# Router logits from the raw rows: centred gate weights and a scale by the reciprocal deviation

### What is the reference?

```python
def _layernorm(x, axis=-1, eps=1e-05):
    m = jnp.mean(x, axis=axis, keepdims=True)
    v = jnp.var(x, axis=axis, keepdims=True)
    return (x - m) / jnp.sqrt(v + eps)
...
    def _L0_ffn_ref(x, Wg, bg, W1, b1, W2, b2):
        xf = x.reshape(-1, d)
        score = jax.nn.softmax(xf @ Wg + bg, axis=-1)      # Wg: 128 x 16
        gate = jnp.max(score, axis=-1)
        idx = jnp.argmax(score, axis=-1)
        ...
        buf = jnp.zeros((n_exp, cap, d), x.dtype).at[idx, safe_pos].add(...)
        h = jax.nn.relu(jnp.einsum('ecd,edh->ech', buf, W1) + b1[:, None, :])
        y = jnp.einsum('ech,ehd->ecd', h, W2) + b2[:, None, :]
        out = y[idx, safe_pos] * gate[:, None]
...
    x = x + _L0_attn_a_ref(_layernorm(x), ...)
    x = x + _L0_ffn_ref(_layernorm(x), ...)
    x = x + _L0_attn_b_ref(_layernorm(x), ...)
    x = x + _L0_ffn_ref(_layernorm(x), ...)
```

### What does the change do?

The gate weights get a centred copy `gate_c`, from which the mean over the 128 features is taken out: in the tables' block one product with a matrix of 1/128 makes the column means and a subtraction removes them. The router transposes the raw rows as soon as they are ready, multiplies them with `gate_c`, and scales the product by each row's reciprocal deviation before the bias is added. The normalised copy and the instructions that wrote it are gone, on ScalarE in the mixer's block and on VectorE in the recurrence; the one-hot has one more VectorE instruction and a wait for the kept deviation. The statistics are still formed, because the rows carry them to the experts. The mixer's first block takes its semaphores from the allocator, and they are cleared by GpSimd before the mixer's output block.

```diff
-    def dve_norm(self, dve, r, par):
+    def dve_stats(self, dve, r, par):
         nc, n, R = self.nc, self.n, self.R[:, par]
         steps = row_stats_steps(n)
-        if self.scalar_norm and not (isinstance(r, int) and r == 0):
-            dve.wait_ge(self.xn, r)
         ch = Chain(dve, self.stats, r * steps)
         row_stats(nc, ch, lambda j: R[:, j, 0:D], n, self.st, self.sm)
         assert ch.n == steps
-        if not self.scalar_norm:
-            for j in range(n):
-                last = nc.vector.tensor_scalar(self.XN[:, j, :], R[:, j, 0:D], self.sm[:, 0, j:j + 1], self.sm[:, 1, j:j + 1],
-                                               ALU.subtract, ALU.mult)
-            last.then_inc(self.xn, 1)
         nc.vector.tensor_copy(R[:, :, C_MEAN], self.sm[:, 0, :])
-        nc.vector.tensor_copy(R[:, :, C_RSTD], self.sm[:, 1, :])
+        nc.vector.tensor_copy(R[:, :, C_RSTD], self.sm[:, 1, :]).then_inc(self.kept, 1)
...
-    def pe_transpose(self, pe, r):
-        pe.wait_ge(self.xn, r + 1)
+    def pe_transpose(self, pe, r, par):
+        pe.wait_ge(self.rows_ready, r + 1)
         for j in range(self.n):
-            last = pe.transpose(self.pT[:, P * j:P * j + P], self.XN[:, j, :], self.t["ident"][:])
+            last = pe.transpose(self.pT[:, P * j:P * j + P], self.R[:, par, j, 0:D], self.t["ident"][:])
         last.then_inc(self.xt_ps, 1)
...
-            last = pe.matmul(self.pL[:, j, :], self.XNT[:, P * j:P * j + P], self.w["gate"][:], start=True, stop=True)
+            last = pe.matmul(self.pL[:, j, :], self.RT[:, P * j:P * j + P], self.w["gate_c"][:], start=True, stop=True)
...
-    def act_norm(self, act, r, par):
-        act.wait_ge(self.stats, (r + 1) * row_stats_steps(self.n))
-        act.wait_ge(self.xt_ps, r + 1)
-        for j in range(self.n):
-            last = act.activation(self.XN[:, j, :], self.R[:, par, j, 0:D], ACT.Identity,
-                                  scale=self.sm[:, 1, j:j + 1], bias=self.sm[:, 2, j:j + 1])
-        last.then_inc(self.xn, 1)
...
+    def dve_onehot(self, dve, r, par):
...
         dve.wait_ge(self.lg_ps, r + 1)
-        ch.link(nc.vector.tensor_tensor(lg[:, 0], self.pL, wide(self.w["gate_b"][:]), ALU.add))
+        dve.wait_ge(self.kept, r + 1)
+        ch.link(nc.vector.tensor_tensor(lg[:, 0], self.pL, tall(self.R[:, par, :, C_RSTD]), ALU.mult))
+        ch.link(nc.vector.tensor_tensor(lg[:, 0], lg[:, 0], wide(self.w["gate_b"][:]), ALU.add))
...
@@ build_mixer_out
+        nc.clear_and_free_semaphores(keep["used"])
...
@@ build_tables
+            pool.memset(share[:], 1.0 / D).then_inc(share_set, 1)
...
             nc.vector.tensor_copy(t["tri16"][:], tri[:])
+            dve.wait_ge(mean_ps, 1)
+            nc.vector.tensor_tensor(g["gate_c"][:], g["gate"][:], p_mean[:], ALU.subtract)
+
+        @block.tensor
+        def _(pe):
+            pe.wait_ge(landed, 64)
+            pe.wait_ge(share_set, 1)
+            pe.matmul(p_mean[:], share[:], g["gate"][:], start=True, stop=True).then_inc(mean_ps, 1)
```

More of the change, by code:

```diff
@@ L163, with __init__ @@
 class Router:
-    def __init__(self, nc, ctx, n, bufs, R, w, slots, tables, pT, pL, pC, scalar_norm):
-        self.scalar_norm = scalar_norm
+    def __init__(self, nc, ctx, n, bufs, R, rows_ready, w, slots, tables, pT, pL, pC):
+        self.rows_ready = rows_ready
         sb = lambda name, shape, d=F32: ctx.enter_context(nc.sbuf_tensor(f"{name}{n}", shape, d))
@@ L176, in __init__ @@
         self.pD = pC[:, 256:256 + NE]
-        self.XN = sb("r_xn", [P, n, D])
-        self.XNT = sb("r_xnt", [P, n * P])
+        self.RT = sb("r_rt", [P, n * P])
         self.st = sb("r_st", [P, n, 6])
@@ L184, in __init__ @@
         self.idx = sb("r_idx", [P, bufs, n], I32)
-        self.stats, self.xn, self.xt_ps, self.xt, self.lg_ps, self.small, self.onehot, self.expin, self.exped, \
+        self.stats, self.kept, self.xt_ps, self.xt, self.lg_ps, self.small, self.onehot, self.expin, self.exped, \
             self.count_ps, self.done = (sem("r_" + x) for x in (
-                "stats", "xn", "xt_ps", "xt", "lg_ps", "small", "onehot", "expin", "exped", "count_ps", "done"))
+                "stats", "kept", "xt_ps", "xt", "lg_ps", "small", "onehot", "expin", "exped", "count_ps", "done"))
         self.sent, self.rows_free = sem("r_sent"), sem("r_rows_free")
-    STEPS2 = 5
+    STEPS2 = 6
     STEPS3 = 8
@@ L225, in pe_logits @@
         for j in range(self.n):
-            last = pe.matmul(self.pL[:, j, :], self.XNT[:, P * j:P * j + P], self.w["gate"][:], start=True, stop=True)
+            last = pe.matmul(self.pL[:, j, :], self.RT[:, P * j:P * j + P], self.w["gate_c"][:], start=True, stop=True)
         last.then_inc(self.lg_ps, 1)
-    def act_norm(self, act, r, par):
-        act.wait_ge(self.stats, (r + 1) * row_stats_steps(self.n))
-        act.wait_ge(self.xt_ps, r + 1)
-        for j in range(self.n):
-            last = act.activation(self.XN[:, j, :], self.R[:, par, j, 0:D], ACT.Identity,
-                                  scale=self.sm[:, 1, j:j + 1], bias=self.sm[:, 2, j:j + 1])
-        last.then_inc(self.xn, 1)
     def act_transposed(self, act, r):
         act.wait_ge(self.xt_ps, r + 2)
-        act.activation(self.XNT[:], self.pT[:], ACT.Copy).then_inc(self.xt, 1)
-    def dve_onehot(self, dve, r):
+        act.activation(self.RT[:], self.pT[:], ACT.Copy).then_inc(self.xt, 1)
+    def dve_onehot(self, dve, r, par):
         nc, n, t = self.nc, self.n, self.t
@@ L335, in build_mixer_out @@
         u_landed, stored = ([sem(f"o_{x}{k}") for k in range(BUFS)] for x in ("u_landed", "stored"))
-        rt = Router(nc, ctx, TB, BUFS, R, keep["gatew"], scr["slots1"], keep["tables"], pX, pS, pC, True)
+        rt = Router(nc, ctx, TB, BUFS, R, rows_ready, keep["gatew"], scr["slots1"], keep["tables"], pX, pS, pC)
+        nc.clear_and_free_semaphores(keep["used"])
         block = ctx.enter_context(nc.Block())
@@ L404, in step @@
                     copy_y(b + 1)
-                rt.act_norm(act, b, k)
                 if not first:
@@ L427, in step @@
                 if not first:
-                    rt.pe_transpose(pe, b - 1)
+                    rt.pe_transpose(pe, b - 1, before(k))
                 if not last:
@@ L439, in _ @@
             batches(pe, step)
-            rt.pe_transpose(pe, B - 1)
+            rt.pe_transpose(pe, B - 1, (B - 1) % BUFS)
             rt.pe_logits(pe, B - 1)
@@ L464, in step @@
                 dve.wait_ge(rows_ready, b + 1)
-                rt.dve_norm(dve, b, k)
+                rt.dve_stats(dve, b, k)
                 if not first:
-                    rt.dve_onehot(dve, b - 1)
+                    rt.dve_onehot(dve, b - 1, before(k))
                 if not last:
@@ L474, in _ @@
             batches(dve, step)
-            rt.dve_onehot(dve, B - 1)
+            rt.dve_onehot(dve, B - 1, (B - 1) % BUFS)
             rt.dve_slots(dve, B - 1, (B - 1) % BUFS)
@@ L516, in build_mixer, with sem1 @@
             ps1 = lambda n, s: c1.enter_context(nc.psum_tensor(n, s, F32))
-            sem1 = lambda n: c1.enter_context(nc.semaphore(n))
+            keep["used"] = []
+            def sem1(n):
+                keep["used"].append(nc.alloc_semaphore(name=n))
+                return keep["used"][-1]
             fscale = sb1("fscale", [P, 4])
@@ L1262, in build @@
                   "tri16": sb("t_tri", [P, P], BF16), "ones16": sb("t_ones", [P, P], BF16)}
-        gatew = {"gate": sb("gate_w", [P, NE]), "gate_b": sb("gate_b", [P, NE])}
+        gatew = {"gate": sb("gate_w", [P, NE]), "gate_c": sb("gate_c", [P, NE]), "gate_b": sb("gate_b", [P, NE])}
         keep = {"ident": ident, "cols": cols, "tables": tables, "gatew": gatew}
@@ L1285, in build_tables @@
         empty = keep["empty"]
+        share = ctx.enter_context(nc.sbuf_tensor("share", [P, P], F32))
+        p_mean = ctx.enter_context(nc.psum_tensor("p_mean", [P, NE], F32))
+        share_set, mean_ps = (ctx.enter_context(nc.semaphore("tb_" + n)) for n in ("share_set", "mean_ps"))
         landed = ctx.enter_context(nc.semaphore("tb_landed"))
@@ L1336, in build_recurrent @@
         x_landed, r_landed, stored = ([sem(n + "0"), sem(n + "1")] for n in ("x_landed", "r_landed", "stored"))
-        rt = Router(nc, ctx, CT, 2, R, keep["gatew"], slots, keep["tables"], pX, pS, pS, False)
+        rt = Router(nc, ctx, CT, 2, R, rows_ready, keep["gatew"], slots, keep["tables"], pX, pS, pS)
         block = ctx.enter_context(nc.Block())
@@ L1471, in step @@
                                 pe.wait_ge(xtl, c + 2)
-                            rt.pe_transpose(pe, c - 2)
+                            rt.pe_transpose(pe, c - 2, par)
                         elif m == 2:
@@ L1491, in _ @@
             chunks(pe, step)
-            rt.pe_transpose(pe, NC - 2)
+            rt.pe_transpose(pe, NC - 2, 0)
             down(NC - 1, range(EC - 1))
@@ L1497, in _ @@
             transpose_out(NC - 1)
-            rt.pe_transpose(pe, NC - 1)
```

(9 more changed lines are left out.)

### Where does the old version spend its time?

How to read it: one execution, slowest core, us unless ns; L and a number is a source line. 1 busy time by engine, 2 the same in 40 slices (tenths; PEclk the granted TensorE clock), 3 DMA queues, 4 the chain that set the end, 5 groups by cost and what they waited for, 6 DMA issues and landing times. The chain is left out here.

```text
span 1399.5 us, 21591 instructions
## 1 busy us (share of the span) xinstructions
PE 1009.2 (72%) x6313; PEld 791.6 (57%) x6313; DVE 1012.7 (72%) x2822; ACT 687.6 (49%) x1125; POOL 484.9 (35%) x379
## 2 busy tenths in 40 slices
PE   4445436664665199916999999999999999707993
PEld 1123216564565177714877777777777777605772
DVE  5988967554997289834677777888777776637993
ACT  3366541003332099924555555555555555208993
POOL 0364460002566327770112222222222222320776
PEclk9676657776665599967999999999999999858997
DMA  2176908983331343411001100000000000015330
GB/s 67 38 143 125 194 0 154 198 144 94 92 91 58 106 148 104 163 35 46 8 16 31 31 24 22 20 27 26 26 26 26 27 19 19 20 47 187 100 96 31
DMA packets 121393, 98.88 MB, mean 71 GB/s; under 512 B 8385, under 2 KB 108558, under 8 KB 121352
## 3 DMA queue, kind: packets, MB, share of 16 engines
q1 hardware_dynamic: 112220, 85.96, 25.3%
q0 software_dynamic: 8192, 11.90, 2.7%
q10 hardware_dynamic: 940, 0.54, 0.1%
HBM read 69.05 MB, written 34.47 MB: 74 GB/s over the span
## 5 line engine op out<-in xcount | busy, mean ns | idle before, releaser
L1398 POOL TENSOR_TENSOR b_sf<-b_h,b_sk 128x512 f32<-128x512 f32 x64 | 82.4, 1287 | 405.4 <-DVE b_h L1621 384.1
L1413 PE MATMUL b_pZ<-b_xih,b_Wz_high 128*128 128x512 f32 x256 | 101.9, 398 | 11.2 <-DVE b_xil L1595 11.2
L1075 POOL DMA_INDIRECT x<-e_o,e_token x64 | 85.4, 1334 | 67.1 <-DVE e_o L1221 46.8
L1599 DVE TENSOR_TENSOR b_sl<-b_sf,b_sh 128x512 fp32r<-128x512 f32 x64 | 43.9, 686 | 83.3 <-ACT b_sh L1522 81.9
L1413 PE MATMUL b_pH<-b_xih,b_Wh_high 128*128 128x512 f32 x256 | 103.7, 405 | 0.4
L1413 PE MATMUL b_pZ<-b_xih,b_Wz_low 128*128 128x512 f32 x256 | 100.4, 392 | 0.0
L1413 PE MATMUL b_pZ<-b_xil,b_Wz_high 128*128 128x512 f32 x256 | 100.3, 392 | 0.0
L947 PE MATMUL pY<-VG,toep 128*128 128x64 f16 (+4 forms) x1920 | 68.3, 202 | 44.0 <-DVE VG L932 36.5
L1413 PE MATMUL b_pH<-b_xih,b_Wh_low 128*128 128x512 f32 x256 | 99.8, 390 | 0.0
L1413 PE MATMUL b_pH<-b_xil,b_Wh_high 128*128 128x512 f32 x256 | 99.8, 390 | 0.0
L1212 DVE TENSOR_TENSOR e_htl<-e_hf,e_hth 128x512 fp32r<-128x512 f32 x128 | 85.9, 689 | 18.5 <-ACT e_hth L1161 18.3
(11 more groups left out here) (241 smaller groups left out, 3002.3 us busy)
## 6 DMA issues: line engine op xcount, KB each, us to landing
toep<-filt_rows SPq DMA_DIRECT2D x16, 1408.0 KB, 16.7
slots<-empty SPq DMA_DIRECT2D x2, 4224.0 KB, 34.4
e_w1f<-in_L_ffn_W SPq DMA_DIRECT2D x32, 256.0 KB, 3.1
e_w2f<-in_L_ffn_W SPq DMA_DIRECT2D x32, 256.0 KB, 2.8
e_rows<-slots SPq DMA_DIRECT2D x2, 3696.0 KB, 15.3
U<-in_L_attn_a_u SPq DMA_DIRECT2D x8, 512.0 KB, 4.1
o_u<-in_L_attn_a_u SPq DMA_DIRECT2D x8, 512.0 KB, 5.0
x<-o_rows SPq DMA_DIRECT2D x8, 512.0 KB, 3.7
```

The lines of the kernel that those rows point to most:

```text
L1075: pool.indirect_dma_start(out=out, out_offset=bass.IndirectOffsetOnAxis(ap=token[:, par, j:j + 1], axis=0), in_=O[:, par, j, :], in_offset ...
L1398: pool.tensor_tensor(SF[:, m, :], H[:, par, m, :], SK[:, par, m, :], ALU.add).then_inc(s_done, 1)
L1413: last = pe.matmul(dst, w[i], x[j], start=start and n == 0, stop=stop and n == len(PARTS) - 1)
L1599: nc.vector.tensor_tensor(S[1][:, m, :], SF[:, m, :], f32(S[0][:, m, :]), ALU.subtract).then_inc(sl, 1)
```

### What were the times without the change?

| | |
|---|---|
| time, median of 3 runs | 1394.77 us (1392.09 to 1397.13) |
| profiled execution, span | 1399.5 us |
| TensorE busy | 1009.2 us, 72% |
| VectorE busy | 1012.7 us, 72% |
| ScalarE busy | 687.6 us, 49% |
| GpSimd busy | 484.9 us, 35% |
| mixer output with first router, 325 to 475 us | TensorE 78.8, VectorE 108.3, GpSimd 78.5 of 150 us |
| a part of the recurrence, 640 to 1100 us | TensorE 431.4, VectorE 344.2, ScalarE 247.6 of 460 us |

### What was expected?

TensorE was taken to set the recurrence's pace, waiting for VectorE in nearly every chunk. Terms -10 - 1 - 4.3 + 2.5 + 2 gave about -11 us: 1384 us, range 1375 to 1392.

### Did it help?

The kernel now needs 1.8% less time.

The changed kernel takes 1369.72 us (median of 4, 1368.04 to 1370.54) against 1394.99 us before (median of 4, 1392.09 to 1397.13): ratio 0.982, 95% interval 0.9802 to 0.9838, so about 25 us less. The profiled execution has a span of 1368.5 us against 1399.5.

The account below looks back on a forecast made before the run.

Parts of the forecast that it names:

- the sum -10 - 1 - 4.3 + 2.5 + 2: Whole kernel: b_xil waits, b_sl waits, last chunk, mixer output, then tables with semaphores; about -11 us.
- Copy in the recurrence: Recurrence: without VectorE's 1.12 us normalised copy, b_xil comes about 1.0 us earlier; 10 us off there, 1 for b_sl.
- the waits for b_xil: Recurrence: TensorE waits for VectorE 13 times, 11.2 us in all; 10 us taken off.
- those for b_sl: Recurrence: 6 TensorE waits, 4.4 us; only 1 us counted off, as other operands come almost as late.
- Last chunk: Recurrence's end: transposes run beside the statistics, one-hot starts about 1234.2 instead of 1238.8; 4.5 us less, 0.2 given back.
- Mixer output: Mixer's output block: ScalarE's copy was hidden, VectorE gets 0.28 us more for each of 8 batches; 2.5 us more.
- Scaling in the recurrence: Recurrence: scaling was charged only at the last chunk, 0.2 us given back.
- Tables and semaphores: Tables' block product and clearing of semaphores: 2 us more together, an estimate without a row.
- The rival that the prediction named: Mixer output batches lose 2 us each, recurrence operand equally late: 16 us lost, 5 gained, 1406 us; slower had 0.06.

### Why the prediction had the sign and less than half of the size

The prediction was 1384 us with a range of 1375 to 1392, and 1369.7 was measured: -25 us instead of -11. The main cause of the gain is the one it named, VectorE's normalised copy in the recurrence, and it was worth about 16 us: with the copy written again as dead work that nobody reads, and VectorE's loops at places where they do not stall, the kernel took 1391.2 us, and without the copy 1375.1. What made the forecast too small is a second cause that it did not have, worth 8 us, and the first cause sized too small by about 5.

- **The step that failed: the sum -10 - 1 - 4.3 + 2.5 + 2 has no term for the blocks whose code is untouched.** It took their time as fixed, without a reason. The centred weights are a new tile of 64 bytes in every partition, and all later tiles move by it, the ring of Toeplitz tiles of the convolution among them. Its loads, which the convolution waits for, then land every 6.7 us instead of 7.25, and the block takes 98.6 us instead of 106.7. This is shown both ways: 64 unused bytes in the kernel before gave 1388.5 us against 1397.0 and a block of 98.9 us, 8.5 us less; the changed kernel without the new tile took 1378.0 us instead of 1369.7 and had a block of 105.7 us, 8.3 us more. At 1378.0 us it would have been inside the predicted range.
- **Copy in the recurrence, forecast -10 us for the waits for b_xil and -1 us for those for b_sl, measured -15.6 together.** The mechanism was right: TensorE, which sets the pace there, waited for VectorE. With half of the copy back the steps grew by 0.48 to 0.55 us, with all of it by 1.02. The term was mis-sized in two ways. The listed mean wait of 0.86 us is counted from the modelled end of the product before; by the starts of the products, a wait listed as 0.89 cost 1.04 (they are 1.27 us apart where 0.23 is normal). And the list of TensorE's product waits leaves out a second wait behind the same copy: the weight loads waited 12 times, 5.4 us in all, for b_bb, the tile that VectorE writes next, and that row is gone after the change. By the starts of the products over two steps, the lost time before the b_xil product fell from 2.12 to 0.71 us, and that before and just after the b_bb product by 0.57: together 0.99 us a step, all but 0.05 of the copy's 1.04. The b_sl waits stayed at 4.4 us, so the 1 us for them was wrong.
- **Last chunk, forecast -4.3 us, measured -4.2.** The forecast was that the transposes run beside the statistics, and they do: the scaling starts when the statistics are kept, 4.75 us after the rows are ready (1208.67 - 1203.92), where the one-hot before started after 9.16 (1238.80 - 1229.64). With the dead copy back the tail was 23.9 and 24.1 us, still 3 us shorter than before: most of this gain is the new order and not the copy's time.
- **Mixer output, forecast +2.5 us for the added VectorE operation, measured +4.0.** The number is near for another reason. One turn of the loop now stalls 2.95 us where it stalled 0.4. With 24 small copies ahead of that loop, in two kernels, the stall is 0.4 us again, and the block took 164.1 and 162.9 us. That is 0.4 to 2.3 us over the two kernels with the old router (162.5, and 161.8 with the 64 unused bytes), with the small copies in it, so the added operations cost no more than was forecast and the stall made up the rest. That taking ScalarE's copy away is worth nothing was not tried by itself.
- **Scaling in the recurrence, not counted in the steps.** Rightly: with the dead copy back and the loops moved, steps are 36.0 to 36.8 us, as before the change, with the scaling in.
- **Tables and semaphores, forecast +2 us, measured +0.6** up to the convolution's first copy. The kernel before with nothing but 64 unused bytes added had the same +0.6, so no cost is shown at all.

The terms do not close exactly. Without the block of the first experts the table's differences add up to -24.4 us, near the -25.3 of the medians, but that block was 6.6 us shorter too, and its length, 145.5 to 152.5 us over eight kernels, stays unexplained.

Why 64 bytes matter to those loads was not tried further. The page "DMA: Bandwidth & Descriptors" of the Trainium skill (section How a descriptor splits into AXI transactions) says that a piece is cut into transactions at boundaries of 256 bytes; it speaks of reads. By the program's allocation the ring moved from byte 117440 to 117504 of each partition; no trace prints the address. If writes into SBUF are cut alike, the pieces of 1408 bytes, which start at 192 and 64 bytes past such a boundary before, need 7 and 6 transactions, and at 0 and 128 after, 6 and 6. That is an estimate by that page of 6.5/6 = 1.083; the measured ratio of the landings is 1.07 to 1.09, so the traces agree with it at these two placements, which does not show that this is the reason.

The rival that the prediction named, batches of the mixer output losing 2 us each, did not come: seven intervals there grew by 3.4 us in all, 2.8 of them in one.

### What carries over to other kernels?

Where one engine sets the pace and waits for another, take the price of a wait from the starts of the instructions around it, and look at the weight loads' waits too: work removed ahead of two waits is paid back at both. A new small tile moves every tile allocated after it, and added instructions move every loop behind them; so compare the untouched blocks, and test with an empty tile or some idle instructions before giving the arithmetic the credit. A dead copy put back can cost more than the copy did, here 38 us instead of 16, if it lengthens a loop so that each turn waits for a fetch of instructions: read the steps without such gaps, or move the loop.

### What did the runs show of the hardware?

- Loads of 1408 KB in pieces of 1408 bytes into SBUF landed every 7.25 us in the two kernels without the added 64 bytes ahead of their destination, and every 6.67 to 6.78 us in the six with them.
- A loop's backward branch on VectorE cost 0.3 to 0.4 us, or 3.0 to 3.3 us, by where the loop lay. Counting VectorE's instructions in the trace, waits and register work included and each loop once, the mixer output's loop runs from 437 to 700 before (0.4 us), 438 to 707 after (3.0) and, moved, 462 to 731 (0.4). The recurrence's runs from 1142 to 1459 before (0.3), 1148 to 1463 after (0.4), 1150 to 1469 with half of the dead copy (0.3), 1152 to 1475 with all of it (3.2), and 1232 to 1555 when that is moved (0.4). A start one instruction later and six more inside made the first one stall.
- From 800 to 1120 us the kernel whose recurrence's loop stalls had 21 instruction transfers of 8 KB, and the same kernel with the loop moved had none.
- The page "Runtime: NRT & Kernel Launch" of the Trainium skill (section Instruction fetch mechanics) says that an engine such as VectorE holds two blocks of 256 instructions and has to fetch when a branch goes outside them. All the stalls agree with it, and so do the loops without one, if 61 to 66 instructions stand ahead of the first one counted; that offset is an estimate fitted to these loops and was not measured. The page gives no time for it; the runs give 3.0 to 3.3 us a turn.
